# Zero products between the last steps of an expert loop, and two groups' steps in another order

### What is the reference?

```python
x = x + 0.5 * _L1_ffn_ref(_layernorm(x), ...)        # fourth layer
x = x + _L1_attn_ref(_layernorm(x), ...)             # fifth: linear attention
x = x + 0.5 * _L1_ffn_ref(_layernorm(x), ...)        # sixth layer, the last

def _L1_ffn_ref(x, Wr, br, W1, b1, g1, be1, W2, b2):
    ...
    topk_w, topk_idx = jax.lax.top_k(softmax(x @ Wr + br), 2)
    topk_w = topk_w / sum(topk_w)
    h = x @ W1[e] + b1[e]                            # for each expert e
    h = gelu(layernorm(h, g1[e], be1[e]))
    expert_out = h @ W2[e] + b2[e]
    y = sum(expert_out[topk_idx] * topk_w)
```

### What was edited?

At the end of each loop, 8, 4 and 3 zero products are put into TensorE's order, into the bank that group 12's hidden rows had. TensorE does group 14's second layer (`out(last - 2)`) ahead of group 15's turn (`turn(last - 1)`), and ScalarE does group 15's GELU behind group 14's copy out of PSUM.

```diff
+            idle = HIDDEN_BANKS[(last - 4) % 4]
             pe.wait_ge(pair[0].slot, pair[0].i + 1)
             counts_read(pair[0])
...
             out(last - LEAD - 1)
+            keep_clock(pe, idle, 8)
             turn(last - 3)
             turn(last - 2)
+            keep_clock(pe, idle, 4)
             out(last - 3)
+            out(last - 2)
             turn(last - 1)
-            out(last - 2)
+            keep_clock(pe, idle, 3)
             out(last - 1)
...
             store(last - 4)
             gelu(last - 2)
             out_in(last - 3)
-            gelu(last - 1)
             store(last - 3)
             out_in(last - 2)
+            gelu(last - 1)
             store(last - 2)
             out_in(last - 1)
             store(last - 1)
```

### What does the profiler show before the change?

One profiled execution on the slowest core, in us unless ns is written; L12 is line 12 of the kernel. 1 busy time (PEld: TensorE's weight loads), 2 busy tenths in 40 slices (PEclk: granted clock), 3 DMA queues, 4 the chain that ended last, 5 costly groups with the idle time before them and its releaser, 6 DMA issues.

```text
span 606.1 us, 9395 instructions
## 1 busy us (share of the span) xinstructions
PE 498.7 (82%) x3072; PEld 270.8 (45%) x3072; DVE 461.8 (76%) x1226; ACT 313.6 (52%) x613; POOL 164.0 (27%) x206
## 2 busy tenths in 40 slices
PE   6786989999999999899788899597896888799700
PEld 3452422222222222243356678385554454688600
DVE  4988899988888987555897878667687866978722
ACT  2354456767776677687232767543242102578700
POOL 5020030010000110001474605672101074721764
PEclk8898999999999999999888899877797888889955
DMA  6006400149605012000315294410000013373632
GB/s 207 3 6 167 84 2 0 22 115 195 237 2 140 3 24 47 2 1 1 148 60 166 86 324 130 130 40 23 0 1 1 2 47 107 109 202 108 160 100 65
DMA packets 55773, 49.48 MB, mean 82 GB/s; under 512 B 5406, under 2 KB 47918, under 8 KB 55342
## 3 DMA queue, kind: packets, MB, share of 16 engines
q1 hardware_dynamic: 34974, 31.21, 19.1%
q0 software_dynamic: 4368, 9.54, 5.9%
q10 hardware_dynamic: 16384, 8.13, 4.7%
HBM read 25.90 MB, written 20.60 MB: 77 GB/s over the span
## 4 chain that ended last, share of the span: by engine, by line
PE 47%; DVE 25%; POOL 11%; issue 8%; DMA 5%; ACT 4%; SPq 0%; POOLq 0%; ACTq 0%; DVEq 0%
PE ps L819 9%; DVE arena L867 7%; PE ps L809 7%; PE ps L766 7%; POOL rows_in L1171 5%; POOL arena L1198 5%; PE ps L1287 4%; PE ps L1260 3%; PE ps L1270 1%; PE ps L1638 1%; PE ps L1243 1%; DMA row<-in_rows 1%; PE ps L1582 1%; ACT arena L1770 1%; PE ps L1574 1%
## 5 line engine op out<-in xcount | busy, mean ns | idle before, releaser
L867 DVE TENSOR_REDUCE arena<-ps 128x1 f32<-128x1024 f32 x128 | 150.7, 1217 | 25.1 <-PE ps L766 24.7
L932 ACT ACTIVATE arena<-ps 128x512 f32<-128x512 f32 x256 | 138.4, 601 | 55.1 <-PE ps L809 52.8
L809 PE MATMUL ps<-arena 99*128 99x512 bf16 x256 | 85.4, 383 | 1.2 <-ACT arena L932 1.1
L766 PE MATMUL ps<-arena 96*128 96x512 bf16 x256 | 76.6, 381 | 7.0 <-DVE arena L867 6.7
L1198 POOL DMA_INDIRECT arena<-rows_out,route x64 | 61.1, 955 | 67.8 <-DMA rows_out<-arena 46.1
L1171 POOL DMA_INDIRECT rows_in<-xl,route x64 | 62.6, 978 | 52.7 <-DVE route L1123 34.5
L819 PE MATMUL ps<-arena 128*32 128x512 f32 x512 | 68.2, 605 | 1.9 <-ACT arena L928 1.3
L809 PEld LDWEIGHTS ps<-arena 99*128 99x128 bf16 x256 | 22.2, 97 | 72.9 <-ACT arena L932 49.8
L254 POOL TENSOR_TENSOR small<-small,nhalf 128x8 f32<-128x8 f32 x11 | 18.2, 1656 | 125.6 <-DVE small L276 125.6
L1355 ACT ACTIVATE arena<-ps,route 128x128 f32<-128x128 f32 x124 | 46.5, 461 | 4.5 <-PE ps L1270 4.3
L207 PE MATMUL ps<-zerob 128*128 128x512 bf16 x148 | 43.9, 450 | 1.4 <-POOL zerob L2096 1.4
(11 more groups left out here) (280 smaller groups left out, 828.5 us busy)
## 6 DMA issues: line engine op xcount, KB each, us to landing
arena<-rows_in SPq DMA_DIRECT2D x28, 256.0 KB, 4.5
rows_out<-arena ACTq DMA_DIRECT2D x28, 256.0 KB, 3.2
rows_in<-zerob SPq DMA_DIRECT2D x2, 1920.0 KB, 11.1
arena<-att_parts SPq DMA_DIRECT2D x12, 256.0 KB, 8.8
arena<-in_consts SPq DMA_DIRECT2D x2, 1024.0 KB
arena<-zerob SPq DMA_DIRECT2D x1, 2048.0 KB, 10.8
arena<-att_parts SPq DMA_DIRECT2D x14, 128.0 KB, 7.8
att_parts<-arena SPq DMA_DIRECT2D x6, 256.0 KB
```

What stands on the lines that cost most here:

```text
L766: ins = pe.matmul(ps[:, bank + keys, :], a_qs[0:96, b, h, j * P:(j + 1) * P], a_ks[0:96, b, h, keys * 512:(keys + 1) * 512], start=True, s ...
L809: pe.matmul(ps[:, score_bank(n), :], a_ks[0:99, b, h0 + h4, i * P:(i + 1) * P], a_qs[0:99, b, h0 + h4, half * 512:(half + 1) * 512], start ...
L867: nc.vector.tensor_reduce(a_nm[:, o % 2, k:k + 1], ps[:, bank:bank + 2, :].rearrange("p a b -> p (a b)"), AX.X, ALU.max, negate=True).then ...
L932: nc.scalar.activation(a_p[:, n % 16, :], ps[:, score_bank(n), :], ACT.Exp, scale=0.25).then_inc(a.ex, 1)
```

### What were the times without the change?

| | |
|---|---|
| time, median of 3 runs | 608.53 us (607.31 to 613.16) |
| the profiled execution's own time | 607.88 us |
| its span | 606.1 us |
| TensorE (PE) busy | 498.7 us, 82% |
| VectorE (DVE) busy | 461.8 us, 76% |
| ScalarE (ACT) busy | 313.6 us, 52% |
| GpSimd (POOL) busy | 164.0 us, 27% |
| mean granted TensorE clock | 0.912 |

### What happened to the run time?

About level: a run takes 0.48% more time than it did.

| | before | after |
|---|---|---|
| time, median of 42 runs each | 609.31 us (604.78 to 613.79) | 612.53 us (607.47 to 617.71) |
| ratio to before | | 1.0048, 95% interval 1.0030 to 1.0066 |
| span of the profiled execution | 606.1 us | 607.8 us |
| mean granted TensorE clock | 0.912 | 0.923 |
| TensorE busy | 498.7 us, 3072 products | 500.4 us, 3102 products |

The kernel became slower by 0.48%, which is 2.9 us of 609.3 (1.8 to 4.0). The thirty added products are the fifteen of each loop. The ratio compares the means of the runs, without three of the 42 runs after that lie over 1.5% above the fastest; the medians of all runs differ by 3.2 us. It says more than the difference of two single spans, which here is 1.7 us. Over the runs the mean granted clock ranged from 0.901 to 0.926 before and from 0.906 to 0.926 after, so the two values in the table show no gain.

The account below looks back on a forecast made before the run. The second loop's last gathers were taken to lead straight to the kernel's end, so a later last store delays it. 608.5 + 2.5 - 3.3 = 607.7 us; predicted 607.8 us, range 604.5 to 611.5.

Parts of the forecast that it names:

- The second loop: End of the second expert loop: last store 3.3 us later, kernel end +2.5 us, between +0.9 and +3.3.
- The eight products between group 12's second layer and group 13's turn: End of an expert loop: eight zero products stand where TensorE doesn't wait, delaying the work by 1.7 us.
- The new order: End of an expert loop: group 15's turn and GELU go behind group 14's second layer instead of beside it, +1.6 us.
- The four products under two GELUs and the last three under one: End of an expert loop, behind the turns: these zero products run under ScalarE's GELUs, with no delay counted.
- Thinner traffic: Between last store and first last gather, a 5.8 us wait: a store 3.3 us later costs only +2.5 us.
- keeping full clock saves an estimated 3.3 us on the chain: Behind the first loop: shorter TensorE idle stretch keeps 2.4 GHz for sixteen decay and sixteen value products, saving 3.3 us.
- The other side it named: Idle stretch still drops the clock, or the drop moves later, and both loops' tails cost in full: 612 us.

### Why was the prediction wrong?

The kernel was forecast to stay the same, at 607.8 us with 611.5 as the upper bound; it took 612.53 us, a ratio of 1.0048 (1.0030 to 1.0066). Against a forecast gain of 0.7 us it lost 2.9 us. The forecast started from the 608.53 us of three runs; in 42 runs the kernel before took 609.31 us, and that 0.8 us is no step of the argument. From 608.53 us the same ratio gives 611.4 us, just under the bound.

**The main cause.** In the second loop the last store of expert rows comes 3.07 us later, the sixteen last gathers wait for it, and they lead straight to the end. The first of them is 2.37 us later, of a measured 2.9 us (1.8 to 4.0). Two runs show this. With the whole change in the second loop alone the ratio was 1.0042 (1.0014 to 1.0070), and the gather was 2.04 us later. With nothing but this store delayed by 6.40 us, by thirty zero products ahead of the last group's second layer, the gather came 5.53 us later and the kernel took 1.0082 (1.0053 to 1.0112) of its time, which is 5.0 us.

**The second loop: right, and well sized.** The prediction put the store 3.3 us later and the end 2.5 us; the trace has 3.07 and 2.37.
- The eight products between group 12's second layer and group 13's turn, said to cost 1.7 us since TensorE doesn't wait there, moved group 13's second layer by 1.67 us.
- The new order, said to cost 1.6 us by putting group 15's turn (0.4 us) and GELU (1.1 us) in series, which add up to 1.5, cost 1.39 us: with the order alone changed, group 15's second layer started 8.16 us behind group 12's instead of 6.77 us.
- The four products under two GELUs and the last three under one were free, as said. The last three are so only because of the new order: with the products alone the last store was 2.25 us later, 0.58 more than the first eight explain.
- Thinner traffic was said to give back 0.8 us (3.3 less 2.5). The store landed in 2.42 us instead of 3.12, which gives back 0.70 us.
- The times of the two parts are less sharp than the trace. With the products alone the kernel took 3.3 us more (1.6 to 5.0) while the gather came 1.59 us later; with the order alone 1.4 us more (0.1 us less to 2.9 more), the gather 1.37 us later.

**The step that failed: "keeping full clock saves an estimated 3.3 us on the chain".** The prediction took it that the first loop's longer end would shorten TensorE's idle stretch and so keep 2.4 GHz into linear attention. The stretch did shorten. Before, TensorE had been idle for some 4 us when the clock fell. With the change it had been idle for about 0.9 us, with 1.42 us of work in the 2 us from 388 to 390, and yet the clock fell within 0.3 us of the same place. In another execution with the old end of the loop it had fallen after 2.4 us of idleness. The sixteen value products took 3.61 us, against 3.62 before. So 3.3 us of the sum never came, and that is nearly all of the 3.6 us between the forecast change and the measured one. Filling the stretch with twenty more products in the kernel before held the clock to about 394 us. It then fell all the same, the value products took 3.61 us, and the time stayed (0.9973 to 1.0020). What a kept clock would have been worth, no run shows.

The Trainium skill ("TensorE: Matmul & The Clock Gate", Part 1: The HAM clock gate) says that the array has two levels, 1.2 and 2.4 GHz, set by how busy it has lately been, and that the stretches in which this is judged run freely and don't start with the kernel. The traces agree on the levels: the windows show 1.00, 0.50, and means between them only where it changed. They agree with the second as far as the same end of a loop kept its clock in one execution and lost it in another (below). A gain that hangs on an idle stretch being a few microseconds shorter was too uncertain for the likeliest case.

**The other side it named.** The sentence on the strongest way to a slower kernel, that "the idle stretch still drops the clock", gave 612 us and is what happened in this point. That 612 is so close to the measured 612.53 us is partly luck, as the 0.8 us of the starting value is in the latter. Its second half, that both loops' tails would cost in full, isn't shown. With the change in the first loop alone, linear attention started 22.71 us behind the first gather, against 22.73 before, and the ratio was 1.0029 (0.9997 to 1.0060). The trace of that run has no loss up to the second loop either, the interval allows one of up to 3.7 us, and the half microsecond between the gather's 2.37 us and the measured 2.9 us stays open.

**What the zero products were worth.** As far as six tails show, they hold the clock at the loop's end: in all four profiled tails with the whole change (two of them in kernels that had it in one loop alone) and in both with the products alone it was full up to the last product. With the new order alone it fell in both tails, costing 0.64 us in the second. With the old end of the loop, seven tails were profiled in five executions: in six the last store came 8.56 or 8.57 us behind group 12's second layer, in one, where the clock fell, 10.32 us. Even that, 1.75 us in one of seven, is less than the 3.07 us that the change costs every time.

### What carries over to other kernels?

A filler product is free only where the engine waits at that point of its own order, for longer than the filler takes. Read it off the idle time in front of the next instruction: a filler where that is zero is paid in full. A change at the end of a loop that runs twice should be priced for each place by what waits for the loop's last result: here a last store some 3.1 us later showed at the end of the kernel and nowhere in its middle. And a gain that needs the clock to stay up through a half-filled stretch belongs in the range, not in the likeliest sum, until a row shows it kept with as little work.

### What did the hardware show that was not expected?

- The clock fell while TensorE was at work. With twenty zero products in the idle stretch behind the first loop, it went from 1.00 to 0.50 at about 394 us, when the decay products (16 columns wide) had just begun, and stayed low to about 401 us though TensorE was busy for 2.00 of every 2 us. Before it fell the engine had been busy for 0.89 and 0.96 us of the two stretches of 2 us.
- Between the last store's landing and the first of the last gathers lie 2.70 to 2.72 us in all eight kernels' traces, 2.56 of them a stretch in which GpSimd waits for nothing that the profile shows (chain lines "issue"). It is the same however long GpSimd had waited for the landing: 0.14 us before, and 5.8 us where only the last store was delayed (8.51 us idle, less these 2.7). With the change, in the first loop the gather followed the issue of the last store in 2.95 us (389.35 to 392.30), in the second in 5.13 us (577.76 to 582.89). The cause wasn't tried. This stretch is about as long as what the change costs.
